# One expert layer of a four-layer model: all experts on all tokens, or tokens sorted by expert

## What was changed

Layer 1's layernorm, router and experts are replaced by one block, `sparse_ffn`. It routes each token to a slot in a list of 24 tiles of 128 slots: the tokens of an expert fill whole tiles, rounded up, one expert after the other. A token's rank in its expert comes from matmuls of the one-hot with a triangle and with ones. GpSimd scatters the 16 tiles of normalised tokens to their slots in HBM with 16 indirect DMAs; the sorted list is fetched back in six groups of four tiles, transposed, and each tile is multiplied by the weights of its own expert, which TensorE finds in SBUF through a register read from `owner_at`. The weights of all eight experts are loaded and split first and stay in SBUF. Results go to HBM, are gathered back by 16 indirect DMAs, and are added to x. `prepare` also builds the constants and clears the slot list with six DMAs of 256 KB. The layernorm semaphores count the calls made, not the index. In the diff, lines that are only "..." leave out tile and semaphore allocations, the transposes and the same order of calls on each engine.

```diff
@@ -66,6 +66,9 @@
                 attention_wide(nc, M, n)
             else:
                 attention(nc, M, n)
+            if n == 1:
+                sparse_ffn(nc, M, d)
+                continue
             layernorm(nc, M, 2 * n + 1, split=n > 0, plain=True, bias=None)
...
+    M.ones16, M.upper16 = sb("ones16", [P, P], F16), sb("upper16", [P, P], F16)
+    M.count = sb("count", [P, 1, 64], F32)
+    M.slots = nc.dram_tensor("slot_scratch", [24 * P, D], F32, kind="Internal").ap()
+    M.results = nc.dram_tensor("result_scratch", [24 * P, D], F32, kind="Internal").ap()
...
+                sp.wait_ge(cleared, 24 // TQ * 16)
...
+                fill(zero_rows[:])
+                for i in range(24 // TQ):
+                    pool.dma_start(M.slots[i * QB:(i + 1) * QB, :].rearrange("(t p) f -> p t f", p=P), zero_rows[:]
+                                   ).then_inc(cleared, 16)
...
-            ALL_ZEROED = 28
+            ALL_ZEROED = 33
...
-        stat0 = k * (NT + 5)
+        seen = M.norms
+        M.norms += 1
+        stat0 = seen * (NT + 5)
...
-                dve.wait_ge(s["rstd"], k + 1)
+                dve.wait_ge(s["rstd"], seen + 1)
...
+def sparse_ffn(nc, M, d):
+    E, F, FC = 8, 512, 4
+    NS, NG, GT = 24, 6, 4
+    W1, WE = 2 * F, 3 * 2 * F
+    TB, RB, CB, AB, GB, YB = 7, 5, 6, 0, 2, 5
...
+
+        W = sb("weights", [P, E, WE], F16)
+        raw = sb("weights_raw", [P, 2, 3 * F])
...
+            @block.sync
+            def _(sp):
+                sp.dma_start(rw[:], d["L1_router"]).then_inc(small_loaded, 16)
+                sp.dma_start(rb[:, 0, :], d["L1_router_b"]).then_inc(small_loaded, 16)
+                for e in range(E):
+                    if e >= 2:
+                        sp.wait_ge(w_lo, 2 * (e - 1))
+                    sp.dma_start(raw[:, e % 2, 0:W1], d["L1_w1"][e]).then_inc(w_loaded[e % 2], 16)
+                    sp.dma_start(raw[:, e % 2, W1:].rearrange("p (f n) -> p f n", f=FC),
+                                 d["L1_w2"][e].rearrange("(f p) n -> p f n", p=P)).then_inc(w_loaded[e % 2], 16)
+                sp.wait_ge(scattered, NT * 16)
+                for g in range(NG):
+                    if g >= 4:
+                        sp.wait_ge(s_turned, g - 3)
+                    sp.dma_start(sorted_x[:, g % 4], M.slots[g * QB:(g + 1) * QB, :].rearrange("(t p) f -> p t f", p=P)
+                                 ).then_inc(fetched[g], 16)
+                for g in range(NG):
+                    sp.wait_ge(y_done, g + 1)
+                    sp.dma_start(M.results[g * QB:(g + 1) * QB, :].rearrange("(t p) f -> p t f", p=P), y_sb[:, g % 2]
+                                 ).then_inc(y_stored[g % 2], 16)
...
+                def low(e):
+                    pool.wait_ge(w_hi, 2 * e + 1)
+                    nc.gpsimd.tensor_tensor(W[:, e, W1:2 * W1], raw[:, e % 2, 0:W1], W[:, e, 0:W1], ALU.subtract
+                                            ).then_inc(w_lo, 1)
+                    pool.wait_ge(w_hi, 2 * e + 2)
+                    nc.gpsimd.tensor_tensor(W[:, e, 2 * W1 + F:], raw[:, e % 2, W1:], W[:, e, 2 * W1:2 * W1 + F],
+                                            ALU.subtract).then_inc(w_lo, 1)
+
+                pool.wait_ge(var, 1)
+                nc.gpsimd.tensor_tensor(rstd[:], ve[:], M.neghalf[:], ALU.pow).then_inc(rstd_done, 1)
+                for e in range(E - 2):
+                    low(e)
+                pool.wait_ge(slots_done, 1)
+                for t in range(NT):
+                    nc.gpsimd.indirect_dma_start(M.slots, bass.IndirectOffsetOnAxis(slot_at[:, t:t + 1], 0),
+                                                 M.xn[:, t, :], None).then_inc(scattered, 16)
+                for e in range(E - 2, E):
+                    low(e)
+                for i in range(2):
+                    pool.wait_ge(y_stored[i], NG // 2 * 16)
+                pool.wait_ge(scattered, NT * 16)
+                for t in range(NT):
+                    nc.gpsimd.indirect_dma_start(M.xn[:, t, :], None, M.results,
+                                                 bass.IndirectOffsetOnAxis(slot_at[:, t:t + 1], 0)
+                                                 ).then_inc(gathered[t // TQ], 16)
+
...
+                pe.wait_ge(small_loaded, 32)
+                for t in range(NT):
+                    if t % TQ == 0:
+                        pe.wait_ge(xt_done, t // TQ + 1)
+                    ins = nc.tensor.matmul(ps[:, 4, t * E:(t + 1) * E], M.xt[:, t * P:(t + 1) * P], rw[:],
+                                           start=True, stop=True)
+                ins.then_inc(logits, 1)
+
+                pe.wait_ge(picked, 1)
+                hot = one16[:].rearrange("p t e -> p (t e)")
+                for t in range(NT):
+                    nc.tensor.matmul(ps[:, CB, 0:E], M.ones16[:], hot[:, t * E:(t + 1) * E],
+                                     start=t == 0, stop=t == NT - 1)
+                nc.tensor.matmul(ps[:, RB, 0:NT * E], M.upper16[:], hot, start=True, stop=False, skip_group_check=True)
+                for s in range(1, NT):
+                    ins = nc.tensor.matmul(ps[:, RB, s * E:NT * E], M.ones16[:], hot[:, 0:(NT - s) * E],
+                                           start=False, stop=s == NT - 1, skip_group_check=True)
+                ins.then_inc(ranked, 1)
+
+                at = {}
+
+                def turn(g):
+                    pe.wait_ge(fetched[g], 16)
+                    if g >= 1:
+                        pe.wait_ge(s_hi, g)
+                        pe.wait_ge(s_lo, g)
+                    for i in range(GT):
+                        ins = nc.tensor.transpose(ps[:, TB, i * P:(i + 1) * P], sorted_x[:, g % 4, i, :], M.ident[:])
+                    ins.then_inc(s_turned, 1)
+                    at[g] = [pe.value_load(owner_at[0:1, g * GT + i:g * GT + i + 1], min_val=0, max_val=(E - 1) * WE)
+                             for i in range(GT)]
+
+                flat = W[:].rearrange("p e w -> p (e w)")
+
+                def product(g, bank, col):
+                    for i in range(GT):
+                        cols = slice((g % 4) * QB + i * P, (g % 4) * QB + (i + 1) * P)
+                        o = ps[:, bank, i * P:(i + 1) * P]
+                        hi, lo = flat[:, bass.ds(at[g][i] + col, P)], flat[:, bass.ds(at[g][i] + W1 + col, P)]
+                        nc.tensor.matmul(o, hi, M.xt_hi[:, cols], start=True, stop=False, skip_group_check=True)
+                        nc.tensor.matmul(o, hi, M.xt_lo[:, cols], start=False, stop=False, skip_group_check=True)
+                        ins = nc.tensor.matmul(o, lo, M.xt_hi[:, cols], start=False, stop=True, skip_group_check=True)
+                    return ins
+                def chunk(g, f):
+                    k = g * FC + f
+                    if f == 0:
+                        pe.wait_ge(s_hi, g + 1)
+                        pe.wait_ge(s_lo, g + 1)
+                    if k == 0:
+                        pe.wait_ge(w_lo, 2 * E)
+                    if k >= 2:
+                        pe.wait_ge(silu_done, k - 1)
+                    product(g, AB + k % 2, f * P).then_inc(a_ready, 1)
+                    if k >= 3:
+                        pe.wait_ge(mult_done, k - 2)
+                    product(g, GB + k % 3, F + f * P).then_inc(g_ready, 1)
+
+                def result(g):
+                    pe.wait_ge(lo_done, FC * (g + 1))
+                    if g >= 2:
+                        pe.wait_ge(y_done, g - 1)
+                    for i in range(GT):
+                        o, tok = ps[:, YB + g % 2, i * D:(i + 1) * D], slice(i * P, (i + 1) * P)
+                        for f in range(FC):
+                            hi = flat[:, bass.ds(at[g][i] + 2 * W1 + f * P, P)]
+                            lo = flat[:, bass.ds(at[g][i] + 2 * W1 + F + f * P, P)]
+                            nc.tensor.matmul(o, hid_hi[:, g % 2, f, tok], hi, start=f == 0, stop=False,
+                                             skip_group_check=True)
+                            nc.tensor.matmul(o, hid_lo[:, g % 2, f, tok], hi, start=False, stop=False,
+                                             skip_group_check=True)
+                            ins = nc.tensor.matmul(o, hid_hi[:, g % 2, f, tok], lo, start=False, stop=f == FC - 1,
+                                                   skip_group_check=True)
+                    ins.then_inc(y_ready, 1)
+
+                pe.wait_ge(owners_done, 1)
+                turn(0)
+                for f in range(FC - 1):
+                    chunk(0, f)
+                for g in range(NG):
+                    chunk(g, FC - 1)
+                    if g + 1 < NG:
+                        turn(g + 1)
+                        for f in range(FC - 1):
+                            chunk(g + 1, f)
+                    result(g)
...
+            @block.scalar
+            def _(act):
+                def high(e):
```

(234 more changed lines are left out.)

17 lines of the change are left out of this document (13 added, 4 removed).

## The program it belongs to

```python
def _L1_ffn_ref(hidden_states, router_w, router_b, w1, w2):
    B, S, DIM, FFN, E = (4, 256, 128, 512, 8)
    x = hidden_states.reshape(-1, d)
    logits = x @ router_w + router_b
    route = jax.nn.softmax(logits, axis=1)
    max_prob = jnp.max(route, axis=1, keepdims=True)
    max_ind = jnp.argmax(route, axis=1)
    out = jnp.zeros_like(x)
    for e in range(num_experts):
        h = x @ w1[e]
        a, g = jnp.split(h, 2, axis=1)
        y = jax.nn.silu(a) * g @ w2[e]
        out = jnp.where((max_ind == e)[:, None], y, out)
    out = out * max_prob
    return out.reshape(b, s, d)
...
x = x + jnp.tanh(g_ffn[1]) * _L1_ffn_ref(_layernorm(x, axis=-1), ...)
```

## Baseline

| what | value |
|---|---|
| time of the profiled execution | 2664.91 us |
| span in its profile | 2662.8 us |
| PE (TensorE matmul) busy | 2293.9 us, 86% |
| PEld (TensorE weight load) busy | 1535.1 us, 58% |
| DVE (VectorE) busy | 1955.0 us, 73% |
| ACT (ScalarE) busy | 1518.6 us, 57% |
| POOL (GpSimd) busy | 517.3 us, 19% |
| mean granted TensorE clock | 0.922 of full speed |
| layer 1's layernorm before the experts begins (L403) | 734.18 us |
| router's logits are complete, first DVE step (L1783) | 757.49 us |
| first matmul of layer 1's first expert (L1977) | 769.27 us |
| layer 2's layernorm, second DVE step (L406) | 1034.49 us |
| a 512 KB load of expert weights, issue to landing (median) | 3.3 us |

### One profiled run, no edit

How to read it: one execution, slowest core, us unless ns; L and a number is a source line. 1 busy time by engine, 2 the same in 40 slices (tenths; PEclk the granted TensorE clock), 3 DMA queues, 4 the chain that set the end, 5 groups by cost and what they waited for, 6 DMA issues and landing times. The chain is left out here.

```text
span 2662.8 us, 53217 instructions
## 1 busy us (share of the span) xinstructions
PE 2293.9 (86%) x19264; PEld 1535.1 (58%) x19265; DVE 1955.0 (73%) x3972; ACT 1518.6 (57%) x2054; POOL 517.3 (19%) x451
## 2 busy tenths in 40 slices
PE   3699439999969996999999999999679959999777
PEld 3444227888746663455555555555456638888644
DVE  2566457888858886787787877877447758888778
ACT  1257206777635552566666666667468837777511
POOL 2100010000022221343443444444322110000000
PEclk9679669999979997899999999999789969999889
DMA  5001100000010001000000000000010000000000
GB/s 141 0 6 10 19 0 1 0 0 0 1 48 25 24 1 30 8 9 11 11 9 12 9 11 9 11 12 6 1 41 24 1 1 1 0 0 0 1 17 26
DMA packets 68181, 35.68 MB, mean 13 GB/s; under 512 B 40939, under 2 KB 63699, under 8 KB 67670
## 3 DMA queue, kind: packets, MB, share of 16 engines
q1 hardware_dynamic: 63412, 30.84, 4.8%
q10 hardware_dynamic: 4610, 2.71, 0.4%
HBM read 22.75 MB, written 2.10 MB: 9 GB/s over the span
## 5 line engine op out<-in xcount | busy, mean ns | idle before, releaser
L1368 ACT ACTIVATE aw_p<-ps 128x1024 f32<-128x1024 f32 x256 | 262.3, 1024 | 259.8 <-PE ps L1277 259.8
L1452 DVE TENSOR_REDUCE aw_max_part<-ps 128x1 f32<-128x512 f32 x512 | 349.8, 686 | 76.6 <-PE ps L1245 74.1
L1416 POOL TENSOR_TENSOR aw_p_lo<-aw_p,aw_p_hi 128x512 f16<-128x512 f32 x256 | 303.1, 1184 | 498.7 <-ACT aw_p_hi L1370 498.6
L1294 PE MATMUL ps<-ctx_hi_lo,aw_p_hi 128*128 128x194 f16 x2048 | 290.8, 247 | 1.1 <-DVE aw_p_lo L1464 0.7
L1464 DVE TENSOR_TENSOR aw_p_lo<-aw_p,aw_p_hi 128x512 f16<-128x512 f32 x256 | 267.3, 1044 | 22.4 <-ACT aw_p_hi L1370 22.4
L1297 PE MATMUL ps<-ctx_hi_lo,aw_p_lo 128*128 128x97 f16 x2048 | 279.4, 207 | 0.0
L1370 ACT ACTIVATE aw_p_hi<-ps 128x1024 f16<-128x1024 f32 x256 | 260.5, 1018 | 0.0
L428 POOL TENSOR_TENSOR ln_rstd<-ln_var_eps,neg_half 128x16 f32<-128x16 f32 x8 | 23.3, 2918 | 1129.3 <-DVE ln_var_eps L414 1094.8
L2095 DVE TENSOR_TENSOR ex_hidden_lo<-ex_hidden,ex_hidden_hi 128x512 f16<-128x512 f32 x256 | 195.3, 765 | 64.0 <-ACT ex_hidden L2052 63.7
L1245 PE MATMUL ps<-ctxT_hi,aw_queries 96*128 96x512 f16 x512 | 204.1, 400 | 35.8 <-DVE aw_max_part L1452 35.1
L1297 PEld LDWEIGHTS ps<-ctx_hi_lo,aw_p_lo 128*128 128x128 f16 x2048 | 200.3, 98 | 26.0
(11 more groups left out here) (288 smaller groups left out, 5716.7 us busy)
## 6 DMA issues: line engine op xcount, KB each, us to landing
ex_w_raw<-in_L_w SPq DMA_DIRECT2D x8, 512.0 KB, 3.3
ex_w<-in_L_w SPq DMA_DIRECT2D x16, 256.0 KB, 2.8
aw_queries<-aw_queries SPq DMA_DIRECT2D x32, 64.0 KB, 2.0
aw_queries<-aw_q_lo SPq DMA_DIRECT2D x32, 64.0 KB, 2.0
ex_w_raw<-in_L_w SPq DMA_DIRECT2D x8, 256.0 KB, 2.6
raw<-in_L_q SPq DMA_DIRECT2D x3, 512.0 KB, 11.0
raw<-in_L_o SPq DMA_DIRECT2D x3, 512.0 KB, 12.8
raw<-in_L_k SPq DMA_DIRECT2D x3, 384.0 KB, 7.6
```

The lines of the kernel that those rows point to most:

```text
L1294: nc.tensor.matmul(ps[:, bank, at:at + 2 * VW - 2], p_hi[:, n % 3, cols], M.cv[:, kt, 0:2 * VW - 2], start=kt == 0 and t % 2 == 0, stop=False,
L1368: nc.scalar.activation(p[:, n % 2, :].rearrange("p (b q) -> p b q", b=2), s, ACT.Exp, scale=1.0 / QS).then_inc(p_done, 1)
L1416: nc.gpsimd.tensor_tensor(p_lo[:, n % 3, QB:], p[:, n % 2, QB:], p_hi[:, n % 3, QB:], ALU.subtract).then_inc(lo_b, 1)
L1452: nc.vector.tensor_reduce(mpart[:, b % 2, k:k + 1], ps[:, bank, :], AX.X, ALU.max).then_inc(m_done, 1)
```

## Forecast, written ahead of the run

The prediction took TensorE as the bound before the change. The stage was to end 114 us earlier, clearing might give back 4 us, so 2666 - 110 = 2556 us, range 2515 to 2605.

## Timing with the edit

The kernel now needs 4.0% less time.

| | before | after |
|---|---|---|
| median of the runs | 2666.87 us (2664.91 to 2668.88, 4 runs) | 2561.89 us (2555.79 to 2564.41, 4 runs) |
| ratio | | 0.960, 95% interval 0.9587 to 0.9613 |
| span of the profiled execution | 2662.8 us | 2562.6 us |
| span from the layernorm of layer 1's experts to the layernorm of layer 2 | 297.1 us (734.18 to 1031.26) | 189.9 us (739.22 to 929.07) |

The kernel is 105 us faster by the medians, and 100.2 us by the spans of the two traces. In these, three stretches make up the 100.2 us: the stage starts 5.0 us later, takes 107.2 us less, and what follows it takes 2.0 us more (1631.5 us before, 1633.5 us after).

The account below looks back on a forecast made before the run.

Parts of the forecast that it names:

- TensorE bounds the stage before: In the expert stage before the change, TensorE was taken as the bound, busy for 99.41 of 100 us at full clock.
- The phases added stand one behind the other: Router, ranks and slots, weight splits and scatters were all put on the path, since nothing overlaps them; products begin near 805 us.
- 1.3 us for an indirect transfer: For each of the 16 scatters and 16 gathers, an estimated 1.3 us, nearly four times a plain issue's 0.35 us.
- The feared case of 6 us each: Strongest slow side: GpSimd issues 32 indirect transfers one after the other at 6 us each, adding 150 us, to 2706 us.
- 85 us for the products: 864 products of 128 columns (48 us) and 24 float32 transposes, with register addresses and clock: 85 us, range 60 to 115.
- The router ends near 760 us, 26 us after the stage starts, and the slots come 5 us later: At the stage's start, the router was to end near 760 us, with ranks and slots taking some 5 us more.
- 27 us from the last product to the end of the stage: At the stage's end, the last store, 16 gathers and last additions were to need about 27 us, ending near 917 us.
- 4 us for clearing the slots: In the preparation, clearing 1.5 MB of slots during the first loads may give back 4 us of the gain.

## Review

### Why the prediction was right

The main cause of the outcome: eight experts over 16 tiles became one expert over each of 24 tiles, and TensorE, which had been busy for 99.4 of 100 us at the full clock, was left with 864 products of 128 columns instead of 768 of 512 and 1536 of 128, 19% of the columns. The phase of the products fell from 260 to 94 us. That this, and not the block's new form, brought the gain was shown by the new block with every expert on every tile again: with fixed weight addresses, so that its results are not the reference's, it took 2796 us, against 2533 us with the same addresses and six groups of four tiles, and 2668 us for the kernel before the change. The forecast was 2556 us (2515 to 2605), and 2561.9 us were measured; for the stage 183 us were forecast, and 189.9 measured.

- **TensorE bounds the stage before.** Right: what the cut took away from it showed up in the time. With twice the products in the changed kernel it took 2583.9 us, so TensorE's work still counts after the change.
- **The phases added stand one behind the other.** Right. The 107 us saved in the stage are 166 us of products less 59 us for sorting, resident weights and bringing results back. Forecast was that the scatters start 42 us after the stage does, when GpSimd has split the weights of the first six experts, and the trace has 41.9 (781.12 - 739.22).
- **1.3 us for an indirect transfer.** Right by luck, as no row carried it: scatters follow each other every 1.26 us and gathers every 1.25 us. The feared case of 6 us each did not come.
- **85 us for the products.** Too small, and the largest miss of the sum: they took 94 us. The products alone are 48 us, as forecast, and the forecast named register addresses, transposes and the clock for the rest, in one lump of 37 us. It named no wait at the groups, and such waits, with the transposes, made some 17 us of the 46 that the rest took; the clock made 4.5. The largest part was the addresses. With fixed addresses a group of four tiles took 10.3 us instead of 15.7, and the stage was 29 us shorter (160.9 against 189.9): some 24 us are a pause of 0.08 us in each of 288 triples, most of the remainder shorter waits between groups. The granted clock was 0.84 to 0.91 there and 1.00 with fixed addresses, but that was worth only 1 us or so of the 29, as at the lower level the pause vanishes behind the slower products (a triple takes 0.32 us in both kernels). The parts are estimates from start times.
- **The router ends near 760 us, 26 us after the stage starts, and the slots come 5 us later.** The first half held (the one-hot was ready after 26.2 us), but only by two errors that cancel. Normalising took 9.5 us instead of 4.2, since GpSimd subtracted weights at the same time; with GpSimd held back until then it took 4.19 us, and the logits came 8 us sooner, 3 of them because TensorE formed them in 3.7 us instead of 6.8, at the full clock. Against that, the wait of 4.3 us that the kernel before had for the router's bias at that point is gone, as it is now loaded ahead. The second half missed: the slots came 8 us after the one-hot and not 5, with small VectorE instructions drawn out in the same way (1.84, 0.99, 1.65 and 1.07 us). It did not show in the time, as GpSimd's splits ended 8 us after the slots were known.
- **27 us from the last product to the end of the stage.** Right: 26.5 us.
- **4 us for clearing the slots.** Right in kind and nearly in size for the start: the first layernorm starts 3.1 us later than before, and with the clearing put behind the loads it starts 4.5 us sooner. The whole kernel didn't show it: with the clearing behind the loads it took 2562.3 us, in one run. The other 2 us by which the stage starts later came in the first attention, which the diff leaves alone: from 110 to 300 us the granted clock was 0.84 after and 0.87 before. Over the seven traces this attention took from 199 to 207 us in the same code, at 0.84 to 0.89, so nothing here ties the 2 us to the change.

### What to carry to other kernels

Leaving out work pays by what the bound engine drops, less every serial phase that sorting adds: here 166 us against 59 us, and a product phase a third as long for products of which only one in five was left. With three products of 128 columns to each pair of address computations TensorE paused by 0.08 us a triple, and with six it didn't; so such products want more of them to a pair. Merging the computations may do as well, but no run here tried it. And a helper's work on GpSimd should not begin beside the short VectorE instructions that the whole stage waits for: held back until they were done, it left the stage 6.6 us shorter.

### What the runs showed of the hardware

**GpSimd can hold a VectorE instruction until its own ends.** The 16 normalising instructions of the changed kernel, one tile each (min/median/max ns, first and last start):

```profile
L2452 DVE TENSOR_SCALAR x_norm<-x_res,sf_mean,sf_rstd x16: 330/332/2159, 746.4 to 755.6; 128x128 f32<-128x128 f32 x16
```

```profile
746.65 2.12 POOL L2251 TENSOR_TENSOR sf_weights<-sf_weights_raw,sf_weights 128x1024 f16<-128x1024 f32 x1 [0.25 <-ACT sf_weights L2373]
748.73 1.16 POOL L2254 TENSOR_TENSOR sf_weights<-sf_weights_raw,sf_weights 128x512 f16<-128x512 f32 x1
749.84 2.13 POOL L2251 TENSOR_TENSOR sf_weights<-sf_weights_raw,sf_weights 128x1024 f16<-128x1024 f32 x1
```

The median one takes 332 ns, and the longest 2159 ns, as long as a GpSimd subtraction beside it. TensorE's first transpose starts at 746.84 us, the next at 748.91, 750.02, 752.11 and 753.22, each right behind the end of a subtraction, and from the last of them twelve run without a pause. So VectorE isn't slowed evenly: one instruction at a time is held until the subtraction ends. Not every instruction is:

```profile
765.60 0.25 DVE L2470 RECIPROCAL sf_share<-sf_total 128x16 f32<-128x16 f32 x1
765.89 1.84 DVE L2471 TENSOR_SCALAR sf_share<-sf_share,gates 128x16 f32<-128x16 f32 x1
...
768.99 0.29 DVE L2477 TENSOR_REDUCE sf_tiles<-sf_above 128x8 f32<-128x128 f32 x1
```

Subtractions ran from 765.56 to 767.69 us and from 768.76 to 770.93. The RECIPROCAL and the TENSOR_REDUCE, with one input each, ended inside them in 0.25 and 0.29 us; the TENSOR_SCALAR between them was held. The Trainium skill, "SBUF — State Buffer", section "SBUF: two separate sides", states it as a rule: the port pair that GpSimd and VectorE share is an exclusive lock, held for a whole instruction, and on VectorE's side it is wanted by an instruction in a two-port mode or, against a GpSimd instruction that reads SBUF, by one with two SBUF inputs. The trace agrees on the lock, with 2159 ns against 2.13 us, and it fits the condition that the one-input RECIPROCAL and TENSOR_REDUCE passed; which mode an instruction ran in, the trace doesn't show.

**128-column products hold 0.056 us.** With fixed addresses, or with six products to an address pair, products of 128 columns, each with its own weight load, start every 0.056 us at the full clock, as the 38 between 844.8 and 846.9 us in the kernel with fixed addresses did. The Trainium skill, "TensorE: Matmul & The Clock Gate", section "Back-to-back issue gap", gives about 81 ns for such a sustained stream; here the measured 0.056 us decides.

**A lower granted clock beside short pauses.** Between 820 and 880 us the changed kernel's products, with a pause of some 0.06 us after each triple, ran at a granted clock of 0.84 to 0.91, so part of the time at the lower of the two levels (1.2 and 2.4 GHz). With fixed addresses, without those pauses and with waits between groups of 1.6 us instead of 2.3, it was 1.00 in two windows of the same phase, as it was with six products to an address pair. The busy time doesn't foretell this: it was 17.7 of 20 us in the first case and 16.84 in the second. That the pauses are what lowers the clock is not shown, as they and the waits changed together.
